# Window rows in the column sum, up sum loads held back, early ternary down chunks, in an eight-core layer

**Profiler page.** One profiled execution on the slowest core, in us unless ns is written; L12 is line 12 of the kernel. 1 busy time (PEld: TensorE's weight loads), 2 busy tenths in 40 slices (PEclk: granted clock), 3 DMA queues, 4 the chain that ended last, 5 costly groups with the idle time before them and its releaser, 6 DMA issues.

```text
span 1421.9 us, 18654 instructions; the slowest of 8 cores (1397.5 to 1421.9 us)
## 1 busy us (share of the span) xinstructions
PE 1089.8 (77%) x6529; PEld 726.0 (51%) x6529; DVE 572.9 (40%) x826; ACT 573.4 (40%) x752; POOL 429.0 (30%) x240
## 2 busy tenths in 40 slices
PE   1766777686647767889355789999999977699996
PEld 0223677676637753334133556777777733244442
DVE  0003000303000012583766556786767887432234
ACT  0000331022413225520357675777863455654421
POOL 4887878888831000000411111001100002700000
PEclk9999889999957888999777789999999998789998
DMA  9999999999959997896059777888863265864214
GB/s 292 332 336 329 330 333 298 277 311 262 298 191 313 325 304 255 266 303 228 1 192 297 264 280 237 287 279 272 281 207 117 75 237 197 304 210 148 89 60 178
DMA packets 62192, 348.20 MB, mean 245 GB/s; under 512 B 7453, under 2 KB 7837, under 8 KB 26141
## 3 DMA queue, kind: packets, MB, share of 16 engines
q1 hardware_dynamic: 40965, 203.86, 44.0%
q0 software_dynamic: 21136, 143.14, 30.6%
HBM read 329.67 MB, written 17.83 MB: 244 GB/s over the span
## 4 chain that ended last, share of the span: by engine, by line
PE 35%; DMA 26%; POOL 12%; ACT 9%; DVE 9%; issue 8%; DVEq 0%; ACTq 0%; POOLq 0%; SPq 0%
DMA mem<-x_full 14%; PE pb L880 13%; POOL mem L510 12%; PE pb L819 8%; DMA mem<-wv 5%; PE pb L836 4%; PE pb L717 4%; ACT mem L1476 3%; DMA mem<-wdn 3%; PE pb L729 2%; PE pb L696 2%; DMA mem<-wup 2%; DVE mem L1078 2%; DMA mem<-wo 2%; DMA mem<-xo_t 1%
## 5 line engine op out<-in xcount | busy, mean ns | idle before, releaser
L510 POOL TENSOR_TENSOR mem<-mem 128x2048 f32<-128x2048 f32 x63 | 284.1, 4510 | 48.4 <-DMA mem<-x_full 47.5
L819 PE MATMUL pb<-mem 128*128 128x256 bf16 x2048 | 244.1, 279 | 15.6 <-ACT mem L1476 13.2
L880 PE MATMUL pb<-mem 128*128 128x512 fp8e4 x1024 | 230.3, 387 | 27.3 <-ACT mem L1476 26.7
L819 PEld LDWEIGHTS pb<-mem 128*128 128x128 fp8e4 x2048 | 202.9, 100 | 57.0 <-issue 22.2
L880 PEld LDWEIGHTS pb<-mem 128*128 128x128 bf16 x1024 | 100.8, 99 | 155.6 <-issue 41.1
L1476 ACT ACTIVATE mem<-mem 128x2048 fp8e4<-128x2048 f32 x64 | 126.0, 1993 | 62.8 <-DVE mem L1078 62.8
L1456 ACT ACTIVATE mem<-mem 128x2048 f32<-128x2048 f32 x60 | 114.3, 1906 | 86.5 <-DMA mem<-wup 66.1
L836 PE MATMUL pb<-mem 128*128 128x512 bf16 x512 | 125.3, 389 | 11.3 <-DVE mem L1240 11.3
L565 PE MATMUL pb<-mem 128*104 128x512 f32 x128 | 67.0, 674 | 62.7 <-DMA mem<-wq 62.7
L1078 DVE TENSOR_SCALAR mem<-mem 128x2048 f32<-128x2048 f32 x64 | 85.1, 1348 | 27.1 <-DMA mem<-wdn 21.6
L696 PE MATMUL pb<-mem 128*128 128x104 f32 x512 | 72.7, 312 | 27.0 <-DMA mem<-wv 25.8
(11 more groups left out here) (149 smaller groups left out, 1249.3 us busy)
## 6 DMA issues: line engine op xcount, KB each, us to landing
mem<-x_full POOLq DMA_DIRECT2D x64, 1024.0 KB, 12.9
mem<-wup POOLq DMA_DIRECT2D x32, 1024.0 KB, 13.0
mem<-wdn POOLq DMA_DIRECT2D x32, 1024.0 KB, 7.5
mem<-wdn SPq DMA_DIRECT2D x32, 1024.0 KB, 6.7
mem<-wup SPq DMA_DIRECT2D x28, 1024.0 KB, 9.2
mem<-wup_park SPq DMA_DIRECT2D x96, 256.0 KB, 5.5
mem<-wq SPq DMA_DIRECT2D x16, 1024.0 KB, 14.9
mem<-wk_t SPq DMA_DIRECT2D x16, 1024.0 KB, 14.8
```

The lines of the kernel that those rows point to most:

```text
L510: g_x.up(gp.tensor_tensor(acc[:, :], acc[:, :], xsl[i][:, :], AX.add), ("x", j))
L819: mm = te.matmul(pb[b][:, i * 256:(i + 1) * 256], ups[up_slot(n)][:, cc * 128:(cc + 1) * 128], xq[:, cc * T + q * 256:cc * T + (q + 1) * 256],
L880: mm = te.matmul(pb[t][:, :], hq[t][:, fc * 128:(fc + 1) * 128], w8d[i % 16][:, j * 512:(j + 1) * 512], start=(fc == 0), stop=(fc == NFCH ...
```

**Timings so far.**

| what | value |
|---|---|
| median of 3 runs | 1416.88 us |
| profiled execution, its time / its span | 1423.47 / 1421.9 us |
| busy: TensorE, VectorE, ScalarE, GpSimd | 1089.8, 572.9, 573.4, 429.0 us |
| last add of the column sum begins | 399.27 us |
| value weights' last chunk begins on the chain | 518.55 us |
| transfers' busy share 0 to 100 / 440 to 500 / 640 to 700 / 700 to 800 us | 0.97 / 0.99 / 0.41 / 0.67 |
| mean bandwidth | 245 GB/s |

**Task.**

```python
mask[i, j] = (i % 10 == 0) and i <= j < i + 10
probs = softmax((q @ k.T / sqrt(128)) * mask)      # all other scores are 0, not -inf
x = layernorm(x + (probs @ v) @ wo + bo)

def hbitlinear(x, w):
    xq = act_quant(fwht(x), 8)                     # per row: 127 / max|x|, round
    s = mean(abs(w))                               # one scale for the whole matrix
    wq = clip(round(w / s), -1, 1) * s             # ternary
    return xq @ wq.T

h = square(relu(hbitlinear(x, w_up)))
y = layernorm(x + hbitlinear(h, w_down))
```

**Change tried.** It does three things. The column sum takes 56 tiles of `x_rest` (the rows that are in none of the core's windows) and adds the 13 windows (80 rows each, loaded for mixing in any case) at set places between them. The sum loads of up weights wait: 3 to 10 for steps of the Hadamard transform, 11 to 16 for steps of the output weights, the rest behind them; the up scale is made later, the additions of the attention mean to tiles 4 to 7 move from GpSimd to VectorE, and up chunk 4 is loaded early. The eight down chunks of the first quarter are loaded, rounded and signed during the fourth pass of the up matmuls; down loads go to GpSimd's queue, with a fourth buffer, and the attention part of the residual is added by an accumulating transfer in place of GpSimd.

```diff
-NX = 64
+NX = 56
+WIN_AT = [38, 39] + list(range(45, 56))
...
-UPSLOT = WSLOT + [5, 1, 2, 0, 3, 4]
+UPSLOT = (WSLOT + [5]) * 2 + WSLOT + [4]
...
             def vals(w):
                 if w >= 2:
                     sp.wait_ge(p_at.sem, p_at["g", w - 2, 3])
+                    sp.wait_ge(g_x.sem, g_x["w", w - 2])
...
-            for w in range(8):
+            keys(0)
+            keys(1)
+            vals(0)
+            vals(1)
+            for w in range(2, 8):
                 keys(w)
-            for w in range(4):
-                vals(w)
+            vals(2)
+            vals(3)
...
+                if j == 4:
+                    sp.wait_ge(v_z.sem, v_z["ol", 15])
+                elif j == 14:
+                    sp.wait_ge(v_z.sem, v_z["add", NT - 1])
+                else:
+                    sp.wait_ge(a_w.sem, a_w["sgn", 0, j - 5 if j < 14 else j - 6])
...
+            up_load(4)
             sp.wait_ge(v_at.sem, v_at["band"])
...
-                    out=out[:, :], in_=x_full[j * 128:(j + 1) * 128, :]), j)
+                    out=out[:, :], in_=x_rest[j * 128:(j + 1) * 128, :]), j)
...
+                for w in range(NWIN):
+                    if min(WIN_AT[w], NX - 1) == j:
+                        gp.wait_ge(g_x.sem, g_x.n)
+                        gp.wait_ge(d_xw[w % 2].sem, d_xw[w % 2][w])
+                        g_x.up(gp.tensor_tensor(
+                            acc[0:KW, :], acc[0:KW, :], xws[w % 2][0:KW, :],
+                            AX.add), ("w", w))
+                        gp.wait_ge(g_x.sem, g_x["w", w])
+            gp.wait_ge(g_x.sem, g_x["w", NWIN - 1])
+            for s in [31] + list(range(31)):
                 i = s % 3 if s < 28 else WSLOT[s - 28]
...
+                if 3 <= s < 11:
+                    gp.wait_ge(p_z.sem, p_z["hx", (s - 3) // 2,
+                                            (s - 3) % 2 * 4])
+                elif 11 <= s < 17:
+                    gp.wait_ge(p_at.sem, p_at["w", 53 + 2 * (s - 11)])
...
-            for t in range(4, NT):
-                if t == 4:
-                    gp.wait_ge(v_z.sem, v_z["out", NT - 1])
-                    gp.wait_ge(a_z.sem, a_z["hm", 3])
-                g_z.up(gp.tensor_tensor(hx[t][:, :], hx[t][:, :], hm[:, :],
-                                        AX.add), ("add", t))
...
+            def y_add(t):
+                if t == 0:
+                    gp.wait_ge(d_bp.sem, d_bp["all"])
+                gp.wait_ge(d_yl[t].sem, d_yl[t][t])
+                src = band_park if t == 0 else \
+                    AP(band_park.tensor, band_park.offset + (NQ - 1) * D,
+                       [[0, 128], [1, D]])
+                d_ya[t].dma(gp.dma_start(out=ys[t][:, :], in_=src,
+                                         accum_op=AX.add), t)
+
+            for i in range(12):
+                dn_load(i)
             for t in range(NT):
+                y_add(t)
+            for i in range(12, 32):
+                dn_load(i)
...
-                if m in (54, 56):
-                    wround(1, (m - 54) // 2)
...
+                if 53 <= m < 61:
+                    wround(1, m - 53)
...
+                if 53 <= m < 61:
+                    wsign(1, m - 53)
-            for j in range(6):
-                wsign(1, j)
             quant2(6)
-            for j in range(6, 8):
-                wsign(1, j)
```

More of the change, by code:

```diff
@@ L88, in _stage @@
     shared = {
-        "x_full": x,
         "wq": np.ascontiguousarray(arr("attn_wq")),
@@ L113, in _stage @@
         nq = -(-(t0 + T) // 10) - q0 // 10
-        xw = np.ascontiguousarray(xpad[q0:q0 + KW * NWIN])
+        xw = np.array(xpad[q0:q0 + KW * NWIN])
+        rest = np.concatenate([x[:q0], x[q0 + KW * NWIN:]])
+        more = len(rest) - NX * 128
+        if more > 0:
+            xw[S - q0:S - q0 + more] = rest[NX * 128:]
         mask = np.zeros((128, 2, KW + 1), np.float32)
@@ L125, in _stage @@
         m["x_own"] = own
+        m["x_rest"] = np.zeros((NX * 128, D), np.float32)
+        m["x_rest"][:len(rest)] = rest[:NX * 128]
         m["xo_t"] = np.ascontiguousarray(
@@ L158, in scratch @@
         return nc.dram_tensor(name, shape, dt, kind="Internal").ap()
-    x_full = din("x_full", [S, D])
+    x_rest = din("x_rest", [NX * 128, D])
     x_own = din("x_own", [T, D])
@@ L257, in build_program @@
         hm = at(R3, D)
-        q16 = [at(o, D, F16) for o in (196608, 200704)] + \
+        q16 = [at(o, D, F16) for o in (122880, 126976)] + \
             [at(t % 2 * 4096, D, F16) for t in range(2, NT)]
@@ L277, in build_program @@
         hq = [at(o, DF, BF16) for o in hq_off]
[L278 to L286, removed]
+        wds = [at(o, D) for o in (49152, 57344, 114688, 122880)]
+        w8d = [at(65536 + 2048 * i, D, F8) for i in range(16)]
+        ys = [at(o, D) for o in (172032, 180224, 188416, 131072, 139264,
+                                 147456, 155648, 163840)]
+        dump2 = [at(R6 + 1024 + 1024 * i, 512, BF16) for i in range(2)]
         d_c, d_q, d_bo, d_pk = sig("d_c"), sig("d_q"), sig("d_bo"), sig("d_pk")
@@ L298, in build_program @@
         d_up = [sig(f"d_up{i}") for i in range(12)]
-        d_wd = [sig(f"d_wd{i}") for i in range(3)]
+        d_wd = [sig(f"d_wd{i}") for i in range(4)]
         d_wa = [sig(f"d_wa{i}") for i in range(2)]
-        d_bp, d_mb, d_bl = sig("d_bp"), sig("d_mb"), sig("d_bl")
+        d_bp = sig("d_bp")
+        d_ya = [sig(f"d_ya{i}") for i in range(8)]
         d_yl = [sig(f"d_yl{i}") for i in range(8)]
@@ L321, in slot_up @@
         def slot_up(j):
-            return UPSLOT[j] if j < 10 else UPSLOT[4 + (j - 10) % 6]
+            return UPSLOT[j] if j < 15 else UPSLOT[9 + (j - 15) % 6]
         def block_at(m):
@@ L337, in build_program, with wd_slot @@
             flip_at[s0 + 8] = (t, (2, 3))
+        def wd_slot(i):
+            return i % 2 if i < 8 else (i - 6) % 4
         abs_at = {}
@@ L402, in sync_prog @@
             sp.wait_ge(p_at.sem, p_at["g", NWIN - 1, 3])
+            sp.wait_ge(g_x.sem, g_x["w", NWIN - 1])
             d_bo.dma(sp.dma_start(out=bob[:, :], in_=bcast_rows(bo_d, NS)),
@@ L412, in sync_prog, with up_load @@
                 weights(i)
+            def up_load(j):
+                if j == 4:
[4 more added lines that the diff above has]
+                    sp.wait_ge(a_w.sem, a_w["sgn", 0, j - 5 if j < 14 else j - 6])
+                d_wq[slot_up(j)].dma(sp.dma_start(
+                    out=wst[slot_up(j)][:, :], in_=wup_d[j]), j)
+            up_load(4)
             sp.wait_ge(v_at.sem, v_at["band"])
             d_bp.dma(sp.dma_start(out=band_park, in_=band[:, :]), "all")
[L417 to L424, removed]
-                d_wq[slot_up(j)].dma(sp.dma_start(
-                    out=wst[slot_up(j)][:, :], in_=wup_d[j]), j)
-            for j in range(4, 32):
+            for j in range(5, 32):
                 up_load(j)
@@ L440, in sync_prog @@
                     out=upsb[up_slot(n)][:, :], in_=wup_park[n % 32]), n)
[L441 to L458, removed]
+            for t in range(NT):
+                if t == 0:
                     sp.wait_ge(p_f.sem, p_f["h", 7, 7])
+                    sp.wait_ge(v_f.sem, v_f["s1", 7, 7])
+                elif t == 3:
+                    sp.wait_ge(a_f.sem, a_f["qa", 6])
+                elif t == 5:
                     sp.wait_ge(a_f.sem, a_f["qa", 7])
-                    sp.wait_ge(v_f.sem, v_f["q", 7])
-                elif t == 7:
-                    sp.wait_ge(g_y.sem, g_y["add", 0])
                 d_yl[t].dma(sp.dma_start(
                     out=ys[t][:, :], in_=x_own[t * 128:(t + 1) * 128, :]), t)
[L467 to L487, removed]
             for t in range(NT):
@@ L514, in gpsimd_prog @@
                     x_load(j + 3)
-            gp.wait_ge(g_x.sem, g_x["x", NX - 1])
-            for s in range(32):
+                for w in range(NWIN):
[8 more added lines that the diff above has]
+            for s in [31] + list(range(31)):
                 i = s % 3 if s < 28 else WSLOT[s - 28]
@@ L542, in gpsimd_prog, with dn_load @@
                                              in_=wdn_d[s]), s)
-            gp.wait_ge(d_bl.sem, d_bl["all"])
-            gp.wait_ge(d_mb.sem, d_mb["all"])
+            def dn_load(i):
+                b = wd_slot(i)
+                if i < 2:
+                    gp.wait_ge(a_w.sem, a_w["abs", 1, 30 + i])
+                elif i == 8:
+                    gp.wait_ge(a_f.sem, a_f["qa", 5])
+                elif i != 9:
+                    gp.wait_ge(a_w.sem, a_w["sgn", 1, i - 2 if i < 8
+                                            else i - 4])
+                d_wd[b].dma(gp.dma_start(out=wds[b][:, :], in_=wdn_d[i]), i)
+            def y_add(t):
+                if t == 0:
+                    gp.wait_ge(d_bp.sem, d_bp["all"])
[7 more added lines that the diff above has]
+                dn_load(i)
             for t in range(NT):
[L546 to L549, removed]
+                y_add(t)
```

(137 more changed lines are left out.)

15 lines of the change are left out of this document (3 added, 12 removed).

**Estimate beforehand.** Four stretches were touched, each with its own limit, the first GpSimd's column sum. The terms 13 - 30 + 17 - 22 - 15 + 4 gave -33 us, so 1384 us, range 1348 to 1415.

**After the run.** Change in run time: +1.4%.

The changed kernel takes 1436.32 us (median of 4 runs, 1433.78 to 1441.93), the kernel before 1417.24 us (1416.88). The ratio is 1.0143 with a 95% interval of 1.0103 to 1.0182: slower by 19 us, where 33 us less was forecast. Ratios leave out executions in the chip's slower state, and where a median counts some of them, the median without them stands behind it in brackets. The profiled execution took 1437.71 us with a span of 1436.2 us; its slowest core is core 3, while the page before is of core 0. Stages are therefore compared on core 3 of both traces (span 1412.8 us before), unless another core is named.

A forecast was written before the change was run, and what follows sets the result against it.

The forecast's parts named there:

- to end 18 us sooner: Up matmuls: 22 us won by the early fifth up chunk, less 4 us for added operations in pass four.
- the 22 us for an up chunk loaded early: Up matmuls: the 16.41 us wait for the fifth chunk disappears, with part of 15.6 us waiting before them: -22 us.
- the 4 us for down chunks made in pass four: Pass four of the up matmuls: sixteen more operations on VectorE and ScalarE cost +4 us.
- the 13 us of delay at the column sum: GpSimd's column sum: 63 adds become 55 plus 13 window adds, ending near 417 instead of 404 us: +13 us.
- window 4 in memory at 322 us: Column sum: estimated arrival of window 4, after which the last nine windows are added as they arrive for mixing.
- the 10.6 that I had assumed: Column sum: nine pairs of adds after window 4, at about 10.6 us each.
- forecast 30 us won and 17 lost: Held-back sum loads: shorter waits for value weights and own rows, -30 us; scale delayed behind attention output, +17 us.
- the misread row: Chain of waits, up matmuls: 16.41 us taken as a wait for the fifth up chunk that early loading removes.
- forecast 15 us shorter: Down stage: early chunks remove 26.7 us waiting for signs, less new waits for chunks 12 to 15: -15 us.
- The way to the other side that I had named: Window adds stall until 430 us, sum loads cost 50 instead of 17, pass four and down gain nothing: about 1450 us.
- the 0.54 for faster by over 2%: Whole kernel: chance 0.54 of faster by over 2%, beside 0.37 within 2% and 0.09 slower by over 2%.

**Why the prediction was wrong.**

The forecast was 1384 us (1348 to 1415), faster by 33 us; the kernel takes 1436 us. **The main cause of the loss is the new column sum**, which adds 56 tiles of 128 rows and 13 windows of 80 rows on GpSimd in place of 64 tiles. With the old sum put back alone the changed kernel took 1414.5 us, 0.9945 of the kernel before; the new sum alone put into the kernel before made it slower by 2.1% (1450.5 us, 1.0214). All the rest of the change together is a gain of half a per cent.

The forecast missed by more than that loss. By the stages of core 3 it was off by 56.3 us: 41.0 in the up matmuls, which were to end 18 us sooner and took 23.0 longer, 16.9 at the column sum, and 4.0 in the down matmuls; the stages that the held-back sum loads touch came out 5.6 us better together. So the steps that failed are the 22 us for an up chunk loaded early, the 4 us for down chunks made in pass four, and the 13 us of delay at the column sum.

- **The column sum, forecast 13 us later, came 29.9 us later.** The direction was right, the size off. An add of a window's 80 rows takes GpSimd 4.53 us, that of a 128-row tile 4.51, so 8 adds were traded for 13: 306.7 us of adds instead of 284.5, +22.2 us. The windows also keep it waiting, 21.8 us in all, against 8.3 us less waiting for tiles. GpSimd's adds of the sum, on core 3 before:

```profile
L510 POOL TENSOR_TENSOR mem<-mem 128x2048 f32<-128x2048 f32 x63 | 284.5, 4516 | 42.8 <-DMA mem<-x_full 41.4 <-POOL mem L510 0.5
```

  I had put window 4 in memory at 322 us; its add began at 341.9. From there the nine window adds, with tile adds between them, follow each other every 10.3 us on average, near the 10.6 that I had assumed. The trace of GpSimd on core 3 of the changed kernel shows the stop (start, us, instruction, and in brackets idle time and what ended it):

```profile
320.18 4.51 POOL L484 TENSOR_TENSOR mem<-mem 128x2048 f32<-128x2048 f32 x1 [0.27 <-POOL mem L493]
325.25 0.57 POOL L472 DMA_DIRECT2D mem<-x_rest  x1 [0.56 <-POOL mem L484]
341.89 4.52 POOL L493 TENSOR_TENSOR mem<-mem 80x2048 f32<-80x2048 f32 x1 [16.07 <-DMA mem<-xw]
346.67 4.49 POOL L484 TENSOR_TENSOR mem<-mem 128x2048 f32<-128x2048 f32 x1 [0.27 <-POOL mem L493]
```

  The tile is in memory, but the program has the window first. SyncE, which issues the window loads (x9: windows 4 to 12 for mixing; xw_t: windows for the scores), shows why window 4 comes so late:

```profile
301.07 29.54 SPq L370 DMA_DIRECT2D mem<-xw_t  x5
330.76 79.25 SPq L379 DMA_DIRECT2D mem<-xw  x9
```

  Its load stands behind those of the last windows for the scores, the last of which goes out only when the scores of window 10 are through, at 330.2 us; it was issued at 330.76 and landed at 341.74. The order of these loads is old: before the change window 4 was issued at 318.84 and landed at 330.07 on core 0, so 322 us was too early even for that kernel. Each later window can be loaded only when the one two before is added as well as mixed (SyncE waited 24.5 us for such adds), so mixing is tied to GpSimd too: its last matmul began at 422.3 us, against 391.6 before. With window adds of half the columns (2.35 us each) the sum came 14.4 us earlier and the kernel took 1424.3 us.

- **That eight loads fewer free some transfer time was right, but little could use it.** From 320 to 380 us the transfers' busy share fell from 0.96 to 0.55. With the window adds left out altogether, GpSimd was through by about 350 us, but mixing went on until 406.7 us on core 3, and the kernel took 1410.6 us, not to be told apart from the kernel with the old sum. Before the change the first matmul on the sum began 0.1 to 14.4 us behind the last of mixing on the eight cores, so there was little to win.

- **Holding back the sum loads (up weights loaded for their mean, the up scale), forecast 30 us won and 17 lost, won 50.0 us and lost 31.4.** The direction was right on both sides: the value weights no longer share the transfers with the sum loads, and the loads kept for later then delay the scale. Of the 50.0 us, 39.1 lie at the value weights, and there 23.8 are shorter waits for transfers (24.8 us before, 1.0 after). I had counted waits alone; a further 15.6 us are the matmuls themselves, 75.1 us before and 59.5 after. The windows view of that stretch, before and after (length, then TensorE, weight loads, VectorE, ScalarE, GpSimd, granted clock, DMA share, GB/s):

```profile
418.00:518.00 100.00, 74.54 (x509) 73.02 (x510) 0.07 (x1) 27.62 (x28) 7.91 (x15) 0.81 0.92 301
448.00:509.00 61.00, 59.22 (x511) 58.96 (x512) 0.07 (x1) 6.01 (x6) 0.00 (x0) 0.97 0.88 289
```

  TensorE stood idle for transfers in the first and ran through in the second; its mean granted clock is 0.81 and 0.97, and a matmul took 319 and 280 ns in the mean. With the loads let go again the kernel took 1454.5 us, 18 us more, and TensorE was back at 74.2 us of value weights and a clock of 0.82. So this part is a gain.

- **The 22 us for up chunk 4 (the fifth) loaded early did not come.** Pass one, the first of the four passes of up matmuls and the one that makes the ternary chunks, took 146.5 us before and 146.2 after on core 3. The row of 16.41 us on the chain of waits, from 725.96 to 742.37 us on core 0 before, was misread in two ways. It is not the fifth chunk: SyncE issued that load at 722.72 and it landed at 729.50; the row is the fourth load issued, that of chunk 7. And it is the life of a transfer, not idle time. VectorE, which rounds the chunks, stood idle for up chunks 5.2 us in the whole of pass one on that core:

```profile
734.81 1.28 DVE L1078 TENSOR_SCALAR mem<-mem 128x2048 f32<-128x2048 f32 x1 [3.31 <-DMA mem<-wup]
...
755.05 1.29 DVE L1078 TENSOR_SCALAR mem<-mem 128x2048 f32<-128x2048 f32 x1 [1.93 <-DMA mem<-wup]
```

  After the change it is 3.7 us on core 3, for chunks 14 and 15: the load of chunk 14 waits until VectorE has added the attention mean to the last own rows (SyncE waited 20.4 us for that), a wait that the change moved there. What sets the pace of pass one is mostly two engines that take turns: ScalarE's signs waited 41.0 us for VectorE's rounding on core 0 before the change, and 50.8 on core 3 after it. The step that failed is taking a transfer on the chain for a wait, and counting it in full without looking at what sets the pace behind it.

- **Pass four, in which the change also rounds and signs eight down chunks, forecast at 4 us, cost 24.3 us.** That is what the up matmuls got back (434.1 to 409.8 us) with the down chunks taken out of it again. I had added up busy time; the cost is a circle between two engines. VectorE rounds a chunk last in a pair's work, ScalarE signs it before the next relu, and VectorE needs that relu to go on. One turn, first ScalarE (L1452 sign, L1572 relu):

```profile
1117.14 2.00 ACT L1452 ACTIVATE mem<-mem 128x2048 fp8e4<-128x2048 f32 x1 [0.37 <-DVE mem L1064]
1119.04 0.58 ACT L1572 ACTIVATE mem<-pb 128x512 f32<-128x512 f32 x1
...
1125.09 2.00 ACT L1452 ACTIVATE mem<-mem 128x2048 fp8e4<-128x2048 f32 x1 [2.38 <-DVE mem L1064]
```

  then VectorE (L1064 round, L1217 square, L1223 low part, L1254 Hadamard pieces):

```profile
1115.77 1.28 DVE L1064 TENSOR_SCALAR mem<-mem 128x2048 f32<-128x2048 f32 x1
1119.79 0.69 DVE L1217 TENSOR_TENSOR mem<-mem 128x512 f32<-128x512 f32 x1 [2.75 <-ACT mem L1572]
1120.59 0.69 DVE L1223 SCALAR_TENSOR_TENSOR mem<-mem 128x512 bf16<-128x512 f32 x1
1121.39 2.36 DVE L1254 TENSOR_TENSOR mem<-mem 128x1024 f32<-128x1024 f32 x2
1123.66 1.28 DVE L1064 TENSOR_SCALAR mem<-mem 128x2048 f32<-128x2048 f32 x1
```

  From round to round it takes 7.89 us (1123.66 - 1115.77), while TensorE's own work on a pair is one of 5.2 us (as between 884.82 and 890.04 us on the chain). Both engines have gaps in that time. That the circle sets the pace is read from the trace; a sign moved one pair later, which would open it, was not tried.

- **The down stage, forecast 15 us shorter, got 11.0 us shorter.** Its matmuls wait 19.0 us for signs instead of 26.7. Part of it is given back as forecast, behind the accumulating transfers; the chain of waits shows it:

```profile
1214.33 17.84 DMA mem<-x_own
...
1232.70 0.53 POOL mem L543
1233.23 0.53 POOL mem L534
...
1234.82 22.43 DMA mem<-wdn
```

  Loads of chunks 12 and on (L534) stand behind the last accumulating transfer (L543) on GpSimd's queue, and that waits for own rows; VectorE stood idle 30.1 us for the first of them. With the early chunks put back behind pass four, this stage took 286.8 us, 26.8 more, and the up matmuls 24.3 less, so in total the early chunks cost what they bring: that kernel took 1441.5 us, the same within the interval.

The way to the other side that I had named was window adds that stop until 430 us and 50 us lost behind the attention, with nothing gained in pass four and the down stage, and a time of about 1450 us. Its first step was right: the last window add ended at 428.6 us. The rest was not: behind the attention 31.4 us were lost, the up matmuls lost 23.0 and the down stage gained 11.0, so that it came near 1436 us is in part luck. By the chances the outcome, 1.4% slower, lies within 2%, which had 0.37; the 0.54 for faster by over 2% was too high, as it rested on the misread row and on a price for pass four that was added up from busy time.

**What to carry to other kernels.**

Before work is moved onto an engine to save transfers, count its instructions and not the rows: here 8 adds became 13, and from 342 us on the stage was as long as its adds. When a sum takes operands that another engine's pipeline loads, it also takes on that pipeline's pace, and ties the pipeline's buffers to its own. A transfer on the chain is as long as the transfer took, and no engine need have stood idle for all of it; find out by its time of issue which load it is, how long the engine behind it was idle (3.31 us during a row of 16.41 us here), and who sets the pace right after it. Look at the order of two engines' programs when each gets one more step in the same round.

**What the runs showed of the hardware.**

GpSimd's add is as long for 80 partitions as for 128 and goes by columns: 4.525 us for 80 x 2048, 4.507 us for 128 x 2048, 2.354 us for 80 x 1024. The Trainium skill, in "GPSIMD Engine Reference", section "Architecture", gives each of the engine's eight cores 16 partitions of its own. If the cores work side by side, it follows that rows left out leave some of them idle and shorten nothing; the trace agrees, with the 4.525 and 4.507 us.

Loads that compete cost TensorE more than the wait: from the first matmul on the sum, the value weights and the Hadamard transform took 211.6 us beside the sum loads and 161.6 us without most of them. At the value weights 23.8 us of that are shorter waits, and 15.6 are shorter matmuls, in a stretch whose mean granted clock is 0.97 instead of 0.81.
